# Seven blocks of the dense chain beside the first convolution instead of beside the row gather

## The diff under test

`dense1` gets 16 turns instead of 23 and `dense2` 34 instead of 27. `copy` has one turn beside each iteration instead of two. `conv1`, which had none, has one beside each iteration, and the turns of `conv2`, `conv3` and `att` are numbered 7 later. The number of turns in all, their work and the turns behind `copy` and behind `att` stay as they were.

```diff
-DENSE1 = 3 * NI + 2
+DENSE1 = 2 * NI + 2
...
         add_pass("copy", kind="copy", gather=(gs_i, gd_i), ngather=2, to=(XS, XD), staged=GS,
-                 slots=(2 * TG, 0, 0, 0, 2), beside=beside("dense1", NI + 1, 2))
+                 slots=(2 * TG, 0, 0, 0, 2), beside=beside("dense1", NI + 1, 1))
         add_pass("conv1", "S D seg z cv out", NJ, slots=(0, 1, 1, 0, 1), kind="conv", m=XS, s=XD, own=True,
-                 w=wE, W=W["1"], tail="relu", out=T[1])
+                 w=wE, W=W["1"], tail="relu", out=T[1], beside=beside("dense2", 1, 1))
         add_pass("conv2", "S D seg z cv out", NJ, GS, slots=(TG, 0, 1, 0, 1), kind="conv", gather=(gi_i,),
-                 table=T[1], s=T[1], own=True, w=wE, W=W["2"], tail="relu", out=T[2], beside=beside("dense2", 1, 1))
+                 table=T[1], s=T[1], own=True, w=wE, W=W["2"], tail="relu", out=T[2], beside=beside("dense2", NI + 1, 1))
...
-            chain_sp(DQ["dense1"], 3 * NI + 1)
+            chain_sp(DQ["dense1"], 2 * NI + 1)
...
-            chain_sp(DQ["dense2"], 3 * NI + 1)
+            chain_sp(DQ["dense2"], 4 * NI + 1)
```

More of the change, by code:

```diff
@@ L1613, in build @@
         add_pass("copy", kind="copy", gather=(gs_i, gd_i), ngather=2, to=(XS, XD), staged=GS,
-                 slots=(2 * TG, 0, 0, 0, 2), beside=beside("dense1", NI + 1, 2))
+                 slots=(2 * TG, 0, 0, 0, 2), beside=beside("dense1", NI + 1, 1))
         add_pass("conv1", "S D seg z cv out", NJ, slots=(0, 1, 1, 0, 1), kind="conv", m=XS, s=XD, own=True,
-                 w=wE, W=W["1"], tail="relu", out=T[1])
+                 w=wE, W=W["1"], tail="relu", out=T[1], beside=beside("dense2", 1, 1))
         add_pass("conv2", "S D seg z cv out", NJ, GS, slots=(TG, 0, 1, 0, 1), kind="conv", gather=(gi_i,),
-                 table=T[1], s=T[1], own=True, w=wE, W=W["2"], tail="relu", out=T[2], beside=beside("dense2", 1, 1))
+                 table=T[1], s=T[1], own=True, w=wE, W=W["2"], tail="relu", out=T[2], beside=beside("dense2", NI + 1, 1))
         add_pass("conv3", ln_sig + "D", NJ, GS, slots=(TG, 0, 1, 1, 1), kind="conv", gather=(gi_i,),
-                 table=T[2], s=T[2], r=XD, own=True, w=wE, W=W["3"], tail="ln", out=T[3], beside=beside("dense2", NI + 1, 1))
-        add_pass("att", "y out", 0, GS, slots=(TG, 0, 1, 0, 1), kind="att", gather=(gi_i,), s=T[3], beside=beside("dense2", 2 * NI + 1, 1))
+                 table=T[2], s=T[2], r=XD, own=True, w=wE, W=W["3"], tail="ln", out=T[3], beside=beside("dense2", 2 * NI + 1, 1))
+        add_pass("att", "y out", 0, GS, slots=(TG, 0, 1, 0, 1), kind="att", gather=(gi_i,), s=T[3], beside=beside("dense2", 3 * NI + 1, 1))
         add_pass("gat", ln_sig + "D th", NJ, slots=(0, 1, 1, 0, 1), kind="conv", m=GX, s=T[3], own=True,
@@ L2019, in _ @@
             copy_act(PQ["copy"])
-            chain_act(DQ["dense1"], 3 * NI + 1)
+            chain_act(DQ["dense1"], 2 * NI + 1)
             barrier(act, "act")
@@ L2029, in _ @@
             copy_act(PQ["att"])
-            chain_act(DQ["dense2"], 3 * NI + 1)
+            chain_act(DQ["dense2"], 4 * NI + 1)
             barrier(act, "act")
@@ L2066, in _ @@
             copy_dve(PQ["copy"])
-            chain_dve(DQ["dense1"], 3 * NI + 1)
+            chain_dve(DQ["dense1"], 2 * NI + 1)
             barrier(dve, "dve_")
@@ L2076, in _ @@
             att_dve(PQ["att"])
-            chain_dve(DQ["dense2"], 3 * NI + 1)
+            chain_dve(DQ["dense2"], 4 * NI + 1)
             barrier(dve, "dve_")
@@ L2108, in _ @@
             copy_pe(PQ["copy"])
-            chain_pe(DQ["dense1"], 3 * NI + 1)
+            chain_pe(DQ["dense1"], 2 * NI + 1)
             barrier(pe, "pe")
@@ L2118, in _ @@
             copy_pe(PQ["att"])
-            chain_pe(DQ["dense2"], 3 * NI + 1)
+            chain_pe(DQ["dense2"], 4 * NI + 1)
             barrier(pe, "pe")
```

## What the kernel has to compute

```python
def gcn_conv(x, W, b, src, dst, num_nodes):      # src, dst with a self loop for every node
    deg = segment_sum(ones_like(dst), dst)
    dinv = where(deg > 0, rsqrt(deg), 0.0)
    h = x @ W
    msg = h[src] * (dinv[src] * dinv[dst])[:, None]
    return segment_sum(msg, dst) + b
...
x = layernorm(x + conv(relu(conv(relu(conv(x, W1)), W2)), W3))      # L0
x = layernorm(x + tanh(attention(x, W, att_src, att_dst) + bias))   # L1
x = layernorm(x + L2(x, edge_attr))                                  # two MLPs with batch norms
x = layernorm(x + 0.5 * hop(x) + 0.5 * hop(hop(x)))                  # L3: mean over incoming edges
```

## Baseline

| what | value |
|---|---|
| time, median of 3 | 6536.49 us |
| the profiled execution's own time | 6555.07 us |
| its span | 6553.1 us |
| PE busy | 4442.2 us (68%) |
| VectorE (DVE) busy | 3159.0 us (48%) |
| ScalarE (ACT) busy | 2407.2 us (37%) |
| GpSimd (POOL) busy | 2274.4 us (35%) |
| granted TensorE clock, mean | 0.813 |

### Profiler output for the unedited kernel

The page is one execution under the profiler, slowest core; times in us unless marked ns, Lnnn a source line. Parts: engine busy times, 40 slices in busy tenths (PEclk is TensorE's granted clock), DMA queues, the critical chain, the costliest instruction groups (busy, mean ns, idle before and its releaser), DMA issues. The chain is left out here.

```text
span 6553.1 us, 95544 instructions
## 1 busy us (share of the span) xinstructions
PE 4442.2 (68%) x24436; PEld 3413.6 (52%) x24436; DVE 3159.0 (48%) x10862; ACT 2407.2 (37%) x5319; POOL 2274.4 (35%) x2356
## 2 busy tenths in 40 slices
PE   4157777778776776767775555678766888897332
PEld 1035555556566665655553553356565666676332
DVE  1035555455533556777865553222333444444644
ACT  3136556444423554444453444322100433343000
POOL 3757777000001444344610000377400133301777
PEclk9999999888878998988787666676756988898555
DMA  1011444233343333343421224422233433345443
GB/s 41 1 42 45 114 120 124 90 112 108 106 106 90 92 93 92 102 111 107 122 68 41 69 61 107 115 61 59 69 107 108 133 117 110 114 130 122 77 70 55
DMA packets 772000, 591.54 MB, mean 90 GB/s; under 512 B 585635, under 2 KB 710866, under 8 KB 771752
## 3 DMA queue, kind: packets, MB, share of 16 engines
q1 hardware_dynamic: 696616, 495.29, 26.3%
q0 software_dynamic: 75264, 95.01, 7.2%
HBM read 326.13 MB, written 265.75 MB: 90 GB/s over the span
## 5 line engine op out<-in xcount | busy, mean ns | idle before, releaser
L330 POOL DMA_INDIRECT ringG<-T,stg x980 | 950.0, 969 | 3359.4 <-DVE stg L339 3062.7
L466 PE MATMUL ps<-Wd,ringG 128*96 128x128 f32 x2352 | 534.9, 342 | 777.8 <-issue 244.6
L466 PEld LDWEIGHTS ps<-Wd,ringG 128*96 128x96 f32 x2352 | 404.7, 211 | 855.6 <-issue 787.2
L369 DVE TENSOR_TENSOR_SCAN zT<-keepT,zT,ps 96x512 f32<-96x512 f32 x343 | 436.3, 1272 | 582.1 <-PE ps L468 356.4
L1282 PE MATMUL ps<-cent,wx 96*125 96x128 f32 (+1 forms) x2016 | 446.1, 306 | 83.1 <-DVE wh L1360 83.1
L1267 PE MATMUL ps<-wx,W 96*96 96x500 f32 (+1 forms) x504 | 265.3, 643 | 258.2 <-DMA wx<-in_xT 197.0
L1283 PE MATMUL ps<-W3C,wh 97*125 97x128 f32 (+1 forms) x2016 | 433.2, 300 | 0.0
L1282 PEld LDWEIGHTS ps<-cent,wx 96*125 96x125 f32 (+1 forms) x2016 | 350.6, 217 | 147.7 <-DVE wh L1360 147.7
L515 ACT ACTIVATE sdv<-mv,epsc 128x4 f32<-128x4 f32 x196 | 58.3, 297 | 966.6 <-DVE mv L405 964.5
L1369 DVE TENSOR_TENSOR wq<-wq,wc 125x384 f32<-125x384 f32 (+1 forms) x252 | 131.6, 557 | 545.4 <-ACT wq L1332 545.4
L1553 DVE TENSOR_REDUCE dss<-wq 125x4 f32<-125x384 f32 (+1 forms) x252 | 139.4, 553 | 518.3 <-ACT wq L1536 518.3
(11 more groups left out here) (326 smaller groups left out, 10460.7 us busy)
## 6 DMA issues: line engine op xcount, KB each, us to landing
ringS<-T SPq DMA_DIRECT2D x294, 192.0 KB
T<-ringO SPq DMA_DIRECT2D x245, 192.0 KB, 2.2
wx<-in_xT SPq DMA_DIRECT2D x200, 187.5 KB
X2T<-w SPq DMA_DIRECT2D x200, 187.5 KB, 2.6
w<-X2T SPq DMA_DIRECT2D x200, 187.5 KB
out_x<-wc SPq DMA_DIRECT2D x200, 187.5 KB
T<-ringS SPq DMA_DIRECT2D x104, 192.0 KB
T<-wc SPq DMA_DIRECT2D x104, 192.0 KB, 1.9
```

Of the source, the lines that this page charges most:

```text
L330: pool.indirect_dma_start(ring[:, j, t, :], None, table, bass.IndirectOffsetOnAxis(ap=stg[:, k, TG * j + t:TG * j + t + 1], axis=0)).then_ ...
L369: dve.tensor_tensor_scan(zT[0:D, b], keepT[0:D, ds(g * GW, GW)], ps[0:D, ZB + b], last, ALU.mult, ALU.add).then_inc(S("z"), 1)
L466: ins = pe.matmul(o, ringG[:, j, t], Wd[:, b, t], start=True, stop=not p["own"])
```

## Forecast, written ahead of the run

GpSimd's gathers were taken to bound the copy stage at 490 us, so its lost turns gain nothing, while conv1 grows to conv2's length: 6536 + 154 - 0 = 6690 us, range 6635 to 6735 us.

## Timing with the edit

New time over old: 1.0214, so slower.

The changed kernel took 6697.16 us (median of 4 runs, 6690.61 to 6701.33), beside 6546.97 us for the kernel before (median of 4, 6535.92 to 6563.97). The ratio is 1.0214, with a 95% interval of 1.0191 to 1.0236: 150 us slower. Its profiled execution has a span of 6688.8 us, beside 6553.1 us.

A forecast was written before the change was run, and what follows sets the result against it.

The forecast's parts named there:

- The gather stage gains 0 to 10 us: In copy, 392 gathers at 1.25 us each keep 490 us; seven turns fewer gain only 0 to 10 us.
- The first convolution grows from 286 to about 440 us, like the second: In conv1, priced by conv2 with the same products and one turn beside each iteration: +154 us.
- Only part of the added work fills idle time: In conv1, PE is busy 194 of 286 us, so some, not all, of the added work fills idle time.
- The clock sets the spread: In conv1, a granted clock of 0.85 rather than conv2's 0.95 would make the stage some 35 us longer.
- The rest of the kernel does not change: Outside copy and conv1, no work changes: conv2, conv3 and att keep seven turns each.
- The other side, 6445 us if the gather stage follows its chain of dense turns: In copy, seven turns of 35 us go: 6536 + 154 - 245, about 6445 us; 1% for faster by over 0.5%.
- The prediction's 35 us a turn: In copy, each of the chain's 14 turns was taken as 35 us beside the gathers.

## Looking back

### Why the prediction was right

The forecast was 6690 us, 154 us over the 6536 us it started from; measured were 6697 us, 150 us over the kernel before. The main cause of the slower kernel is that seven turns of the dense chain left a stage whose length GpSimd's gathers set, where they had cost nothing, for a stage in which each of them lengthens the work of the engines that set it. With the seven turns added to the first convolution and not taken from the gather stage, the kernel took 6699.5 us, as much as the changed kernel: the addition alone makes the loss.

The mechanism and the size were right, but that the total came within 7 us is in part luck. Measured again, the loss was 142 us and not 150; the two stages by themselves give 157 us (160 - 3), and the start of the sum, 6536 us, is at the low end of the kernel before, whose medians were 6547 to 6560 us.

- **The gather stage gains 0 to 10 us.** Right. 392 gathers, one every 1.25 us, took 494 us before and 491 us after. GpSimd waited only for its own issue in both. With the seven turns taken out of this stage and run behind the attention pass instead, the stage stayed at 491 us and the kernel got 234 us slower, 33.5 us for each turn that had been free.
- **The busy shares hide which engine sets the gather stage.** In it matmuls were busy 389 of 493 us (79%) and GpSimd 374 us (76%). Yet GpSimd sets the length, since the rest of its time is a pause of 0.30 us behind each gather, which the busy share leaves out. The Trainium skill, page "Perfetto Trace Analysis", section "Identifying the Most-Contended Engine", takes the engine with the highest occupancy for the bottleneck, but goes for TensorE by the time of its weight loads and by its share of peak work, and not by matmul time. The trace agrees: weight loads were 269 us (55%) and ScalarE 294 us (60%), so of these shares GpSimd's is the highest (the share of peak work was not worked out). The page also calls occupancy a fair measure of how close GpSimd is to its limit; here 76% was all that it could reach.
- **The first convolution grows from 286 to about 440 us, like the second.** Right: 445 us in the changed kernel, beside 438 us for the second convolution in it. So the second convolution, which has the same products and the same turns, was a good likeness, though it issues gathers and the first does not.
- **Only part of the added work fills idle time.** Right, and the runs give the size: in kernels measured side by side the seven turns cost 234 us where nothing runs beside them and 143 us in the first convolution, so it hides some 92 us of them. The prediction had not said which waits would remain. TensorE's wait for the diagonal blocks that ScalarE builds fell from 80 to 10 us, but it came to wait 45 us for VectorE's scan (a running sum over the sorted edges) and 30 us for VectorE's weight blocks at the start of each iteration, which VectorE builds only after it has waited for the chain's tanh (4.84 us in one such place). With both kinds of blocks built ahead, the stage fell from 445 to 425 us and the kernel by 22 us. With 196 of its matrix products left out instead, TensorE had 28 us less to do and the stage fell by only 14 us. So it is set by TensorE's work and by its waits together; what the 85 us of waits that were left with the blocks built ahead (56 of them for the scan) are worth was not separated.
- **The clock sets the spread.** This was the weak step: the prediction feared that the first convolution might be granted only 0.85 and take some 35 us more for it. Measured was 0.93, up from 0.79 without turns and close to the 0.95 of its likeness, so the 35 us did not come. The sum had rested on the likeness and held no such term, so the forecast did not suffer. The 35 us were not tested: no run gave this stage the same work at a lower clock.
- **The rest of the kernel does not change.** Its work did not, but its time in the profiles was 24 us shorter from the second convolution on. So the 160 us that the first convolution grew are 136 us between the two profiled spans; the medians, 142 to 150 us apart, lie between. Profiles of five kernels with this part unchanged, the changed one among them, spread over 20 us (4440 to 4461 us), and the kernel before had 4472 us; why is open.
- **The other side, 6445 us if the gather stage follows its chain of dense turns**, was rightly given little weight. The chain does set that stage with three turns an iteration, but not with two: with three, GpSimd waited 160 us for indices and the seven further turns cost 33.3 us each. The prediction's 35 us a turn was the stage's length divided by 14, and so held some of the gathers' time.

### What to carry to other kernels

Work is free beside a stage up to the length that another engine sets there: here 14 turns of 33 us (466 us) under 490 us of gathers, and not one of them gave anything back when it was taken away. Before moving work from a full-looking stage to an empty-looking one, look at what the engine that ends last waits for: if it waits only for its own issue, the stage will not shrink, and the receiving stage pays. The best price for the receiving stage is a sister stage with the same mixture; its idle time was no measure here, since new waits of 75 us (scan and weight blocks) came where 80 us of old ones had been. The Trainium skill, page "Perfetto Trace Analysis", section "Optimization Strategy", says that interleaving regimes with different most-contended engines may improve performance; the runs here agree (seven turns beside the gathers cost nothing, beside a convolution that needs TensorE too they cost 143 to 150 us).

### What the runs showed of the hardware

In these runs TensorE's granted clock moved with the matmuls of a stage. In the gather stage it fell from 0.93 to 0.70 when half of them went, and half of the work still took 234 of the former 389 us of busy time (half would be 195). In the first convolution it rose from 0.79 to 0.93 when turns were added, and fell to 0.87 when 196 products were left out. The changed kernel shows both levels within one iteration (start, us, engine, line, operation, [idle before]):

```profile
1984.98 1.91 PE L1293 MATMUL ps<-WG,w 97*125 97x128 f32 x16
1991.03 0.74 PE L466 MATMUL ps<-Wd,ringG 128*96 128x128 f32 x2 [4.14 <-DVE Wd L358]
1991.56 0.64 PE L468 MATMUL ps<-Dg,ringS 128*96 128x128 f32 x2
...
1994.12 0.45 PE L468 MATMUL ps<-Dg,ringS 128*96 128x128 f32 x2
1994.41 1.84 PE L1267 MATMUL ps<-wx,W 96*96 96x500 f32 x4
1996.09 0.38 PE L466 MATMUL ps<-Wd,ringG 128*96 128x128 f32 x2
1996.31 0.38 PE L468 MATMUL ps<-Dg,ringS 128*96 128x128 f32 x2
```

The window from 1991 to 1994 us and the one from 1996 to 1999 us (columns as in the windows above; the third number from the end is the granted clock):

```profile
1991.00:1994.00 3.00, 2.97 (x14) 2.98 (x15) 2.20 (x18) 0.37 (x2) 0.00 (x0) 0.50 0.00 0
1996.00:1999.00 3.00, 3.00 (x26) 2.81 (x25) 0.91 (x5) 0.80 (x2) 0.00 (x0) 1.00 0.00 0
```

Behind an idle of 4.14 us a product starts every 0.43 us at a granted clock of 0.50; from 1996 us on, with TensorE busy in between, the same products start every 0.22 us, half of that, at 1.00: the levels of 1.2 and 2.4 GHz. The Trainium skill, page "TensorE: Matmul & The Clock Gate", section "Part 1: The HAM clock gate", describes these two levels and that the engine's recent business decides between them; the trace agrees.

A gather cost GpSimd the same in the stages looked at: one every 1.25 us in the gather stage with 7 or with 14 turns beside it, for rows of 96 floats there and for rows of 2 floats in the table pass ahead of it. Two rows of that pass, in the changed kernel:

```profile
639.14 0.94 POOL L1095 DMA_INDIRECT tabg<-TAB,stg  x1 [0.30 <-issue]
640.39 0.94 POOL L1095 DMA_INDIRECT tabg<-TAB,stg  x1 [0.30 <-issue]
```
